# Graph attention layer: group 0 masked and exponentiated in two halves, row terms ahead of a weight split on ScalarE, last tile shared by VectorE and ScalarE

## The diff under test

Three edits. (1) In group 0 the scores of pairs 0 and 1 go to PSUM bank 0 and those of pairs 2 and 3 to bank 7, with a semaphore after the first half; VectorE masks, adds and takes the maximum half by half, and ScalarE exponentiates two pairs after each half. (2) On ScalarE `row_terms(0)` stands ahead of the wo_hi copy, and all four exponentials of group 0 stand ahead of the first evacuation of group 1's projection, which stood ahead of them. (3) In the last group the third tile's normalisation moves from VectorE to ScalarE, with its shift made on GpSimd; for the fourth, VectorE computes veps and the negated mean, GpSimd only the power, VectorE normalises columns 0 to 255 and ScalarE centres columns 256 to 383 ahead and scales them afterwards. Each part has a store of its own.

```diff
--- before.py
+++ after.py
@@ -49,6 +49,7 @@
 NEG = 1.0e9
 EPS = 1e-5
 WARM_UP = 384, 384, 192
+SHARE = 256
 
 
 def gnn_layernorm_kernel(nc, x, x_t, adj, adj_t, edge, biases, w1_t, w2_t, gcn_w, wo_w, wo_b, out):
@@ -142,6 +143,7 @@
         eps_sb = sb("eps_sb", [P, 3 * PAIRS])
         rstd = sb("rstd", [P, 3 * PAIRS])
         nmr = sb("nmr", [P, 3 * PAIRS])
+        nmean = sb("nmean", [P, 1])
 
 
         adj_max = sb("adj_max", [P, PAIRS, NODES], I32)
@@ -172,6 +174,7 @@
         banks = ctx.enter_context(nc.psum_tensor("banks", [P, 8, 512], F32))
         bank = [banks[:, i, :] for i in range(8)]
         score = bank[0]
+        SCORE0_BANK = bank[0], bank[7]
         GEMM_BANK = [bank[2], bank[3], bank[1]]
         PROJ_BANK = bank[4:7]
         PROJ1_BANK = bank[1:4]
@@ -248,6 +251,8 @@
         mix_part = sem("mix_part")
         xu_ready = sem("xu_ready")
         srow_ready = sem("srow_ready")
+        score_half = sem("score_half")
+        masked_half = sem("masked_half")
         masked = sem("masked")
         expd = sem("expd")
         normed = sem("normed")
@@ -270,6 +275,10 @@
         y_ready = sem("y_ready")
         nmr_ready = sem("nmr_ready")
         y_end = sem("y_end")
+        veps_end = sem("veps_end")
+        nmean_ready = sem("nmean_ready")
+        centred = sem("centred")
+        tail_ready = sem("tail_ready")
 
 
         kinds_ready = sem("kinds_ready")
@@ -370,7 +379,7 @@
 
             return g // 2 if isinstance(g, int) else (g - slot) // 2
 
-        STORES = [HALVES * (GROUPS // 2), HALVES * (GROUPS // 2 - 1) + PAIRS]
+        STORES = [HALVES * (GROUPS // 2), HALVES * (GROUPS // 2 - 1) + PAIRS + 1]
 
         block = ctx.enter_context(nc.Block())
 
@@ -434,11 +443,10 @@
 
             run(sp, body)
             for q in range(PAIRS - 1):
-                if q < HALVES:
-                    sp.wait_ge(y_end, q + 5)
-                else:
-                    sp.wait_ge(y_ready, HALVES * (LAST - 2) + q - 1)
+                sp.wait_ge(y_end, q + 5)
                 sp.dma_start(out_rows[LAST][:, q], y_home(LAST, 1)[:, q]).then_inc(stored[1], 16)
+            sp.wait_ge(y_ready, HALVES * (LAST - 2) + 1)
+            sp.dma_start(out_rows[LAST][:, PAIRS - 1, 0:SHARE], y_home(LAST, 1)[:, PAIRS - 1, 0:SHARE]).then_inc(stored[1], 16)
             again = is_general(sp)
 
             for slot in range(2):
@@ -477,10 +485,16 @@
             def score_stage(g, par):
                 pe.wait_ge(gt_ready, C * (g + 1))
                 for n in range(PAIRS):
+                    into = score
+                    if static(g, 0):
+                        into = SCORE0_BANK[n // HALVES]
+                        if n == HALVES:
+                            mm.then_inc(score_half, 1)
+                            pe.wait_ge(u_ready, 1)
                     for c in range(C):
                         for e in range(2):
                             ts = slice(n * P + e * NODES, n * P + (e + 1) * NODES)
-                            mm = pe.matmul(score[e * NODES:(e + 1) * NODES, n * NODES:(n + 1) * NODES],
+                            mm = pe.matmul(into[e * NODES:(e + 1) * NODES, n * NODES:(n + 1) * NODES],
                                            gt_sb[:, c, ts], xt_sb[:, par, c, ts], start=(c == 0), stop=(c == C - 1))
                 mm.then_inc(score_mm, 1)
 
@@ -741,14 +755,19 @@
             act.copy(gcn_hi[:], gcn_sb[:]).then_inc(gcn_hi_ready, 1)
             act.wait_ge(rk_ready, 2)
             project_out(0)
+            row_terms(0)
             act.wait_ge(wo_loaded, 16)
             act.copy(wo_hi[:], wo_sb[:]).then_inc(wo_hi_ready, 1)
-            row_terms(0)
 
             def weigh(g):
 
-                act.wait_ge(masked, 3 * (g + 1))
+                if static(g, 0):
+                    act.wait_ge(masked_half, 3)
+                else:
+                    act.wait_ge(masked, 3 * (g + 1))
                 for q in range(PAIRS):
+                    if static(g, 0) and q == HALVES:
+                        act.wait_ge(masked, 3)
                     a = act.activation(prob[:, q, :], rel[:, q, :], ACT.Exp, bias=nmax[:, q:q + 1],
                                        accum_out=psum_row[:, q:q + 1])
                 a.then_inc(expd, 1)
@@ -780,9 +799,8 @@
             def body(g, par):
 
                 if static(g, 0):
-                    project_out(1, PROJ1_BANK, range(1))
                     weigh(g)
-                    project_out(1, PROJ1_BANK, range(1, C))
+                    project_out(1, PROJ1_BANK)
                     return
                 split_z(g - 1)
                 if static(g, 1):
@@ -804,10 +822,16 @@
             run(act, body)
             normalise_last(LAST - 1, 0, 2, (0, 1))
             normalise_last(LAST - 1, 0, 3, (2, 3))
-            for q in range(HALVES):
+            for q in range(PAIRS - 1):
                 normalise_last(LAST, 1, q + 4, (q,))
-            act.wait_ge(y_ready, HALVES * (LAST - 1))
-            act.dma_start(out_rows[LAST][:, PAIRS - 1], y_home(LAST, 1)[:, PAIRS - 1]).then_inc(stored[1], 16)
+            end, at = y_home(LAST, 1)[:, PAIRS - 1, SHARE:HID], column(LAST, PAIRS - 1)
+            act.wait_ge(nmean_ready, 1)
+            act.activation(end, end, ACT.Identity, bias=nmean[:, 0:1]).then_inc(centred, 1)
+            act.wait_ge(rstd_ready, LAST + 5)
+            act.wait_ge(centred, 1)
+            act.activation(end, end, ACT.Identity, bias=zero[:, 0:1], scale=rstd[:, at:at + 1]).then_inc(tail_ready, 1)
+            act.wait_ge(tail_ready, 1)
+            act.dma_start(out_rows[LAST][:, PAIRS - 1, SHARE:HID], end).then_inc(stored[1], 16)
 
             with act.If(is_general(act)):
                 with act.Fori(0, TOKENS // P) as n:
@@ -944,21 +968,31 @@
                                       weights[of * SQUARE:(of + 1) * SQUARE, :, j:j + SQUARE])
                 a.then_inc(at_ready, 1)
 
+            def mask_scores(pairs, into, slot, done, count):
+
+                qs = slice(pairs.start, pairs.stop)
+                for q in pairs:
+                    a = dve.scalar_tensor_tensor(rel[:, q, :], into[:, q * NODES:(q + 1) * NODES],
+                                                 srow[:, q:q + 1], adj_sb[:, slot, q, :], ALU.add, ALU.mult)
+                a.then_inc(done, 1)
+                dve.wait_ge(done, count + 1)
+                dve.tensor_tensor(rel[:, qs], rel[:, qs], neg_sb[:, slot, qs], ALU.add).then_inc(done, 1)
+                dve.wait_ge(done, count + 2)
+                dve.tensor_reduce(nmax[:, qs], rel[:, qs], AX_X, ALU.max, negate=True).then_inc(done, 1)
+
             def body(g, par):
 
                 if not static(g, 0):
                     low_z(g - 1)
-                dve.wait_ge(score_mm, g + 1)
+                dve.wait_ge(score_half if static(g, 0) else score_mm, g + 1)
                 dve.wait_ge(negm, g + 1)
                 dve.wait_ge(srow_ready, g + 1)
-                for q in range(PAIRS):
-                    a = dve.scalar_tensor_tensor(rel[:, q, :], score[:, q * NODES:(q + 1) * NODES],
-                                                 srow[:, q:q + 1], adj_sb[:, par, q, :], ALU.add, ALU.mult)
-                a.then_inc(masked, 1)
-                dve.wait_ge(masked, 3 * g + 1)
-                dve.tensor_tensor(rel[:], rel[:], neg_sb[:, par], ALU.add).then_inc(masked, 1)
-                dve.wait_ge(masked, 3 * g + 2)
-                dve.tensor_reduce(nmax[:], rel[:], AX_X, ALU.max, negate=True).then_inc(masked, 1)
+                if static(g, 0):
+                    mask_scores(range(HALVES), SCORE0_BANK[0], par, masked_half, 0)
+                    dve.wait_ge(score_mm, 1)
+                    mask_scores(range(HALVES, PAIRS), SCORE0_BANK[1], par, masked, 0)
+                else:
+                    mask_scores(range(PAIRS), score, par, masked, 3 * g)
                 if not (static(g, 0) or static(g, 1) or static(g, LAST)):
                     dve.wait_ge(statd, PAIRS * (g - 1))
                 if static(g, 0):
@@ -1013,13 +1047,18 @@
                 residual(LAST, 1, q)
                 dve.wait_ge(statd, PAIRS * LAST + q + 1)
                 moments(LAST, (q,))
-            normalise(LAST, 1, LAST + 4, (2,))
+            end, at = y_home(LAST, 1)[:, PAIRS - 1, :], column(LAST, PAIRS - 1)
+            dve.wait_ge(aggrd, LAST + 5)
+            dve.tensor_scalar(veps[:, at:at + 1], mv[:, at, 1:2], EPS, None, ALU.add).then_inc(veps_end, 1)
+            dve.tensor_scalar(nmean[:], mv[:, at, 0:1], -1.0, None, ALU.mult).then_inc(nmean_ready, 1)
 
             dve.wait_ge(rowmax_mm, 1)
             dve.tensor_reduce(all_max[:], score[0:1, 0:P], AX_X, ALU.max).then_inc(allmax_ready, 1)
             dve.wait_ge(allmax_ready, 1)
             dve.tensor_scalar(general[:], all_max[:], 1.0, None, ALU.is_gt).then_inc(general_ready, 1)
-            normalise(LAST, 1, LAST + 5, (PAIRS - 1,))
+            dve.wait_ge(rstd_ready, LAST + 5)
```

(10 more changed lines are left out.)

## The computation

```python
adj = dep_type_matrix != 0
hi_t = x @ W1[:384] + dep_emb[type] @ W1[384:] + W1_b        # per pair (i, j)
hj_t = x @ W2[:384] + dep_emb[type] @ W2[384:] + W2_b
relevance = sum(hi_t * hj_t, axis=-1)                        # 64 x 64 a graph
A = softmax(where(adj, relevance, -1e9), axis=2)
h_syn = relu((A @ x) @ gcn_w + gcn_b)
out = layernorm(x + h_syn @ Wo_w + Wo_b)                     # over 384 features, eps 1e-5
```

## Where the time went without the edit

| what | value |
|---|---|
| time, median of 3 (lowest to highest) | 373.93 us (373.79 to 374.37) |
| profiled execution: its own time, and its span | 374.34 us, 372.5 us |
| mean granted TensorE clock | 0.997 of full speed |
| TensorE matmul busy | 364.6 us, 98% |
| VectorE busy | 274.7 us, 74% |
| ScalarE busy | 179.9 us, 48% |
| GpSimd busy | 145.0 us, 39% |
| TensorE in the chain that ended last | 90% |

### Profiler output for the unedited kernel

How to read it: one execution, slowest core, us unless ns; L and a number is a source line. 1 busy time by engine, 2 the same in 40 slices (tenths; PEclk the granted TensorE clock), 3 DMA queues, 4 the chain that set the end, 5 groups by cost and what they waited for, 6 DMA issues and landing times.

```text
span 372.5 us, 9938 instructions
## 1 busy us (share of the span) xinstructions
PE 364.6 (98%) x3827; PEld 317.0 (85%) x3827; DVE 274.7 (74%) x773; ACT 179.9 (48%) x371; POOL 145.0 (39%) x108
## 2 busy tenths in 40 slices
PE   8998999999999999999999999999999999999994
PEld 5787898988889898898989889898988989888993
DVE  1559868687786868788586777858677785867955
ACT  1665717164272725528272561826346181625562
POOL 1603561716135171523517152261714326141814
PEclk9999999999999999999999999999999999999998
DMA  7995115564442556344355534435543444550033
GB/s 237 342 334 168 39 12 175 169 187 135 141 163 90 177 169 183 105 158 163 94 183 169 178 93 157 159 117 183 169 158 113 131 160 141 171 171 4 2 128 129
DMA packets 43268, 55.48 MB, mean 149 GB/s; under 512 B 10352, under 2 KB 37488, under 8 KB 43248
## 3 DMA queue, kind: packets, MB, share of 16 engines
q1 hardware_dynamic: 42448, 54.30, 46.0%
q10 hardware_dynamic: 800, 0.90, 0.7%
HBM read 42.61 MB, written 12.58 MB: 148 GB/s over the span
## 4 chain that ended last, share of the span: by engine, by line
PE 90%; DMA 3%; SPq 2%; DVE 2%; ACT 1%; issue 0%; POOL 0%; DVEq 0%
PE banks L463 27%; PE banks L465 26%; PE banks L464 25%; PE banks L517 7%; PE banks L483 6%; DMA wo_sb<-in_wo_w_dram 3%; SPq L382 1%; SPq L396 0%; ACT prob L752 0%; ACT wo_hi L745 0%; SPq L389 0%; SPq L392 0%; DVE at_sb L943 0%; DVE rel L955 0%; SPq L393 0%
## 5 line engine op out<-in xcount | busy, mean ns | idle before, releaser
L1132 POOL TENSOR_TENSOR y_sb<-y_sb,wob_sb 128x1536 f32<-128x1536 f32 x15 | 52.8, 3522 | 87.8 <-DVE y_sb L864 73.8
L764 ACT CAST z_hi<-banks 128x512 fp32r<-128x512 f32 x48 | 26.5, 588 | 97.8 <-PE banks L517 92.1
L842 DVE TENSOR_TENSOR y_sb<-banks,y_sb 128x384 f32<-128x384 f32 x60 | 33.4, 556 | 47.3 <-PE banks L465 43.7
L464 PE MATMUL banks<-wo_lo,hs_hi 128*128 128x384 f32 x180 | 60.5, 336 | 0.0
L463 PE MATMUL banks<-wo_hi,hs_hi 128*128 128x384 f32 x180 | 60.5, 336 | 0.0
L465 PE MATMUL banks<-wo_hi,hs_lo 128*128 128x384 f32 x180 | 60.5, 336 | 0.0
L463 PE MATMUL banks<-z_hi,gcn_hi 128*128 128x512 f32 x144 | 58.3, 405 | 0.0
L463 PE MATMUL banks<-xt_hi,m_hi 128*128 128x512 f32 x144 | 57.2, 397 | 0.0
L465 PE MATMUL banks<-xt_hi,m_lo 128*128 128x512 f32 x144 | 56.5, 392 | 0.0
L465 PE MATMUL banks<-z_hi,gcn_lo 128*128 128x512 f32 x144 | 56.4, 392 | 0.0
L464 PE MATMUL banks<-z_lo,gcn_hi 128*128 128x512 f32 x144 | 56.1, 389 | 0.0
(11 more groups left out here) (103 smaller groups left out, 613.5 us busy)
## 6 DMA issues: line engine op xcount, KB each, us to landing
x_sb<-in_x_dram SPq DMA_DIRECT2D x16, 768.0 KB, 4.6
xt_sb<-in_x_t_dram SPq DMA_DIRECT2D x15, 768.0 KB, 6.5
y_sb<-in_x_dram SPq DMA_DIRECT2D x15, 768.0 KB, 4.6
out_dram<-y_sb SPq DMA_DIRECT2D x30, 384.0 KB, 2.5
adj_sb<-in_adj_dram SPq DMA_DIRECT2D x32, 64.0 KB, 3.0
xt_sb<-in_x_t_dram SPq DMA_DIRECT2D x2, 384.0 KB, 6.5
xt_sb<-in_x_dram SPq DMA_DIRECT2D x1, 768.0 KB, 6.1
w2t_sb<-in_w_t_dram SPq DMA_DIRECT2D x3, 192.0 KB, 4.4
```

The costliest lines, as they stand in the source:

```text
L464: pe.matmul(acc, a_hi, b_lo, start=False, stop=False)
L764: act.copy(by_graph(z_hi[:, f, :]), mixed(f)).then_inc(zhi, 1)
L842: dve.tensor_tensor(y_home(g, slot)[:, q, :], out_bank(g, q)[:, 0:HID], y_home(g, slot)[:, q, :], ALU.add).then_inc(added, 1)
L1132: pool.tensor_tensor(y_home(g, slot), y_home(g, slot), wob_sb[:].rearrange("p (o n) -> p o n", o=1).to_broadcast([P, PAIRS, HID]), ALU.add ...
```

## Expected

TensorE, busy for 98% of the span, was taken as the bound; 1.1 us from group 0's wait plus 0.3 us from the tail made 1.4 us, from 373.93 to 372.5 us, range 372.0 to 373.3.

## Measured

The kernel needs nearly the same time, 0.34% less.

| | before | changed |
|---|---|---|
| time, median of 12 each (lowest to highest) | 374.41 us (373.74 to 375.28) | 373.08 us (372.45 to 374.01) |
| ratio, 95% interval | | 0.9966 (0.9955 to 0.9977) |
| profiled execution: own time, span | 374.34 us, 372.5 us | 373.20 us, 371.3 us |

The account below looks back on a forecast made before the run.

Parts of the forecast that it names:

- its one long wait: Group 0: mix starts 1.14 us behind the projection's last matmul, waiting for at_sb; the change takes 1.1 us off.
- the part behind the last matmul: Tail: veps, pow, handover, normalisation and store follow the last moments; the change takes 0.3 us off.
- The fear that the gain comes back as a later wait: Counter-case: 1.1 us return as a TensorE wait, tail pays 0.2 us: 374.1 us; no separate chance given.
- two half passes of masking: Group 0 on VectorE: estimated 2.2 us for two halves against 1.8 for the whole.
- what releases the masking: Group 0: srow, behind wo_hi on ScalarE, releases masking at 24.14 us.
- the reordering: Group 0, ScalarE: with srow ahead of wo_hi, the first half's masking can start at about 23.1 us.
- the projection would become the limit: Group 0: transposes end near 28.5 us, so the projection, ending at 28.83, limits mix.
- Variance plus epsilon on VectorE: Last tile: veps estimated at 0.15 us on VectorE, against 0.34 on GpSimd.
- Sharing the normalisation: Last tile: VectorE's 256 columns 0.34 us, ScalarE's 128, centred ahead, about 0.3, against 0.48 for 384.
- The stores, said to land no later: End of the last tile: the second store should land no later than the first; no size given.

Follow-up runs that it names:

- the run meant to delay the transfer: Changed kernel with row terms behind the wo_hi copy and wo_w's load issued behind group 1's adjacency; 373.24 us, one run.
- the run beside it: Changed kernel with only the row terms put back behind the wo_hi copy, halves kept; 373.20 us, one run.

## Review

### Why the prediction was right in time and wrong in two steps

**The bound and the size of the effect.** The prediction was 373.93 - 1.4 = 372.5 us with a range of 372.0 to 373.3; the changed kernel took 373.08 us, with the kernel before at 374.41 in the same comparison, so 1.27 us less by the ratio (0.86 to 1.68). The starting value of 373.93 was the median of three executions, 0.48 us under that of twelve; the forecast decrease of 1.4 us is the fairer measure, and it was 0.13 us too large. It said that TensorE is busy throughout and that only its one long wait, group 0's mix for the attention weights, and the part behind the last matmul can move the end. Behind mix that held: from the first mix matmul to the end of the last matmul, eight kernels took 336.94 to 336.96 us, whatever was changed around it. The fear that the gain comes back as a later wait was unfounded. That the sum came out so close is in part luck: in the profiled executions the two places gained 1.23 and 0.47 us, 0.3 more than forecast, and the first score matmul came 0.50 us later, for which the prediction had no term.

**Main cause.** TensorE waits less for group 0's attention weights, because they are made from scores masked and exponentiated in two halves. With the edits of group 0 alone the kernel was 1.1 us faster (ratio 0.997, 0.996 to 0.9981; the medians are 0.84 us apart). The stretch from the first score matmul to mix fell from 7.79 us to 6.56 between the two profiled executions, where 1.1 us were predicted. The halving is what pays. Masking starts when the first half of the scores is out, 0.97 us after the first score matmul instead of 1.67, and ScalarE exponentiates the first two pairs while VectorE masks the others. With everything else changed but group 0 masked as a whole, the stretch was 7.50 us; with the halves and the row terms in their old place behind wo_hi, ScalarE's copy of the high part of wo_w, it was 6.56. So 0.94 us come from the halves. Each of these stretches is from one execution, but 6.56 or 6.57 us came in all four with halves and the exponentials ahead of the evacuation, and 7.49 or 7.50 in both without halves where wo_w was in by 22.1 us. The Trainium skill, "Perfetto Trace Analysis", section "Optimizing Scalar/DVE Operations", says that if these engines "aren't saturated, but are causing bubbles on other engines, breaking up instructions may allow work to be completed sooner". This trace agrees: VectorE is busy for 74% and ScalarE for 49% of the span, TensorE's bubble of 1.1 us is gone, and the price was small, since two half passes of masking took 23.65 to 25.80, 2.15 us (predicted 2.2), against 1.77 for one whole pass.

**Missed step: what releases the masking.** The prediction took it from the profile that the row terms (srow), which stood behind wo_hi, gate the masking, and gave the reordering part of the gain. In that one execution it was so: masking started 1.96 us after the first score matmul, released by the row terms. But the transfer of wo_w had landed at 22.6 us there; with the same group 0 code and the transfer in at 22.1, masking started 1.67 us after the first score matmul, released by the scores themselves. The reordering was worth nothing against 7.49 us (7.50 with the order alone). The difference to 7.79, 0.30 us, is what a late transfer cost the old order. In the changed kernel's profile the transfer was just as late after the start of the span (wo_hi started at 22.68), though not after the first score matmul, which came at 22.68 too, and the masking wasn't held up. In the old order it would have been, by an estimate from the rows before: masking began 1.50 us after wo_hi did (22.64 to 24.14), which puts it 1.50 us after the first score matmul instead of 0.97. That the new order protects the halves against such a transfer is thus argued, not shown: the run meant to delay the transfer had it in near 22.1 us, against 21.9 in the run beside it.

**A condition that the prediction left out.** The halves pay in full only because the exponentials stand ahead of the first evacuation of group 1's projection. With that evacuation ahead of them, as it stood before, the stretch was 7.14 us: ScalarE waited for TensorE's third tile of group 1's projection, and the first maximum was 1.04 us old when the exponentials began. That gives back 0.58 of the 0.94 us. Without halves the same order costs nothing (7.49 with the evacuation first, 7.50 with it behind), because ScalarE has nothing to do then anyway: the evacuation was over at 25.28 us and the maximum out at 25.48.

**The new limit.** The prediction said that the projection would become the limit. It did: at_sb, the transposed attention weights, was ready at 29.05 us, mix started at 29.24 and the projection's last matmul ended at 29.32. In the kernel before, mix started 0.15 us after at_sb was ready (29.82 and 29.97), so by an estimate the weights alone would have let it start near 29.20 here, 0.04 us sooner than it did. A shorter chain on VectorE and ScalarE would bring nothing more.

**Missed step: where the last tile's gain lies.** 0.3 us were predicted, 0.47 came in the profile (5.58 to 5.11 us behind the last matmul), and with the last tile's edits alone the kernel was 0.4 us faster (ratio 0.9989, 0.998 to 0.9998). Its parts were missed. Variance plus epsilon on VectorE gave about what was expected: from the end of the moments to the start of the power 0.48 us became 0.26. How much of that comes from the other engine isn't separated, though. On GpSimd this addition took 0.33 us, against 0.19 for each of the three tiles before it, and in both kernels with the old last tile it alone ran beside VectorE's normalisation of the third tile (368.23 to 368.68, the addition 368.40 to 368.73), which the change moved away as well. Sharing the normalisation was to give 0.14 us and gave none: VectorE's 256 columns took 0.41 us, not 0.34, and ScalarE's 128 took 0.49, not 0.3, against 0.48 for all 384 on VectorE. The stores, said to land no later, landed sooner: from the issue of the last one to the end of the span (372.5 and 371.3, read to 0.1 us) 2.60 us became 2.34. The issue in the kernel before, and in the changed one:

```profile
369.90 0.37 ACTq L810 DMA_DIRECT2D out_dram<-xt_sb  x1
...
368.96 0.38 ACTq L834 DMA_DIRECT2D out_dram<-xt_sb  x1
```

The store from ScalarE's queue landed 2.1 us after its issue with 192 KB, in both kernels with the old last tile, and 1.8 to 1.9 us after it with 64 KB, in all six with the new one. The Trainium skill, "ScalarE: Activation LUTs", section "What ACT_TABLE_LOAD costs", gives an activation with a bias operand as 280 ns plus 0.833 ns an element, and 93 ns more for each further operand of that kind; for 128 columns an estimate from these figures is 387 ns for the centring and 480 for the scaling, which also reads a scale. This trace agrees, with 0.39 and 0.49 us.

**Left open.** The changed kernel's profiled execution reached its first score matmul 0.50 us later than the one before. In one profiled execution each, the five kernels with halved scores were there at 22.56 to 22.87 us and the three without at 22.04 to 22.18. The work ahead of it is the same code. In seven of the eight the difference arose before 7.5 us, for the score matmul came 15.47 to 15.48 us after the start of the small edge products. What differed was the time of the six weight products ahead of those, with group 0 masked as a whole and all else changed (first line) and with the edits of group 0 alone (second line):

```profile
4.46 2.33 PE L565 MATMUL banks<-w2t_sb,w1t_sb 128*128 128x385 f32 x6
...
4.27 2.97 PE L572 MATMUL banks<-w2t_sb,w1t_sb 128*128 128x385 f32 x6
```

In the second of these the first three matmuls took 0.98, 0.85 and 0.58 us and the last three 0.49 each; in the first it was 0.71 and then five times 0.49. No transfer was waited for in either, and the granted clock reads 1.00 for both. Four of the five kernels with halves had the long form and none of the three without. The fifth, the changed kernel, had the short form, and lost 0.70 us afterwards, behind a transfer of the second half of x transposed. So there are two causes, and whether the halves have a part in the first isn't known.

The timings bound what is lost there. The stretches behind mix hardly vary, so they can be taken off the median span of the repeated executions: on one chip mix then began at 29.9 us before (372.45 - 336.95 - 5.58) and at 29.0 with the edits of group 0 alone (371.6 - 336.94 - 5.64). By this estimate 0.9 us of the 0.94 to 1.23 arrived; the interval of the timed gain, 0.7 to 1.5 us, doesn't exclude a loss of half a microsecond.

### What to carry to other kernels

When a serial chain over two lightly loaded engines holds up the bound one, cut its operations in half where the input arrives in parts, and look at what stands in order ahead of each half: a wait there returns most of the gain (0.58 of 0.94 us here). The releaser that one execution names next to a transfer can be a matter of when that transfer landed; read a second execution before giving an edit its worth. Splitting an operation of half a microsecond over two engines gains nothing where most of its time doesn't depend on its columns; the smaller last store gained about as much as the arithmetic did (0.26 and 0.21 us, to 0.1 us). A stretch between two fixed points of the trace shows a gain that a single time hides: here the start alone moved by up to 0.83 us from one profiled execution to the next.

### What the runs showed of the hardware

- Half the columns don't take half the time: VectorE's addition took 0.29 us for 128x128 and 0.43 for 128x256, its normalisation 0.41 for 256 columns and 0.48 for 384.
- Adding 1e-5 to 128 values took 0.33 us on GpSimd for the last tile, but 0.19 for each of the three tiles before; on VectorE it took 0.15. The slow one alone overlapped VectorE's normalisation of another tile (0.45 us); that this is the reason wasn't tested.
- A load of 576 KB issued about 3 us later in the same queue took 8.6 us instead of 11.4 and landed near 22.1 us instead of 21.9, in one execution each on two chips.
- The same six matmuls of 385 columns near 5 us took 2.33 us in all in one execution and 2.97 in another, with single ones at 0.49 and 0.85 us, while the granted clock read 1.00 in both.
